# A transformer block on eight cores: attention's units two at a time, output banks copied by two engines

## What was changed

The list of events is now made for two units at a time: both scores, then the P times V of the two units that lie four and three behind, then the fill of both units. P has six places instead of four; its third pair of places takes over the SBUF of the buffer of normalized rows, so ScalarE's first exponential waits until all of these are transposed, and the first normalization after attention waits for the last P times V. At the end of a group VectorE copies bank 4 and ScalarE copies bank 5, each with a semaphore of its own; the steps of the division come one and three units later in the list. The diff:

```diff
--- before.py
+++ after.py
@@ -98,25 +98,30 @@
         total = sum(cost)
         todo = fill_of(c)
         done = 0.0
-        for i in range(PER_PAIR):
+        for i in range(0, PER_PAIR, 2):
             u = lo + i
-            done += cost[i]
+            done += cost[i] + cost[i + 1]
             yield ("score", u)
+            yield ("score", u + 1)
             if u >= 1 and is_diag(u - 1):
                 yield ("mask", u - 1)
-            if u >= 3:
+            if u >= 4:
+                yield ("av", u - 4)
                 yield ("av", u - 3)
                 if u - 3 in GROUP_END:
                     g = GROUP_END[u - 3]
                     yield ("fin", g)
-                    due.setdefault(u + 5, []).append(("recip", g))
-                    due.setdefault(u + 11, []).append(("scale", g))
+                    due.setdefault(u + 6, []).append(("recip", g))
+                    due.setdefault(u + 14, []).append(("scale", g))
+            if is_diag(u):
+                yield ("mask", u)
             for ev in due.pop(u, []):
                 yield ev
             while todo and todo[0][0] <= done / total + 1e-9:
                 yield todo.pop(0)[1]
-    yield ("mask", NU - 1) if is_diag(NU - 1) else ("none",)
-    for u in range(NU - 3, NU):
+    if is_diag(NU - 1):
+        yield ("mask", NU - 1)
+    for u in range(NU - 4, NU):
         yield ("av", u)
     yield ("fin", GROUP_END[NU - 1])
     left = [ev for u in sorted(due) for ev in due[u]]
@@ -216,8 +221,8 @@
     at = {}
     top = base
     for name, size in (("v", 49152), ("q", 32768), ("k", 8192), ("wqk", 12288), ("xt", 32768),
-                       ("wv", 8192), ("p", 8192), ("oab", 12288), ("r", 4096), ("q2", 8192),
-                       ("xs", 16384), ("xn", 4096), ("bv", 4096), ("bo", 4096), ("cst", 1280),
+                       ("wv", 8192), ("xn", 4096), ("p", 8192), ("oab", 12288), ("r", 4096), ("q2", 8192),
+                       ("xs", 16384), ("bv", 4096), ("bo", 4096), ("cst", 1280),
                        ("stg", 2048), ("junk", 2048), ("small", 2496)):
         at[name] = top
         top += size
@@ -232,7 +237,7 @@
     s_wqk = sbuf("s_wqk", 6144, BF16, "wqk")
     s_xt = sbuf("s_xt", 16384, BF16, "xt")
     s_wv = sbuf("s_wv", 4096, BF16, "wv")
-    s_p = sbuf("s_p", 4096, BF16, "p")
+    s_p = sbuf("s_p", 6144, BF16, "xn")
     s_oab = sbuf("s_oab", 3072, F32, "oab")
     s_r = sbuf("s_r", 1024, F32, "r")
     s_q2 = sbuf("s_q2", 4096, BF16, "q2")
@@ -339,7 +344,8 @@
     m_ex = sem("exp_out")
     m_mk = sem("mask_out")
     m_av = sem("av_pe")
-    m_oc = sem("o_copied")
+    m_oa = sem("o_a_copied")
+    m_ob = sem("o_b_copied")
     m_rc = sem("den_inv")
     m_on = sem("o_out")
 
@@ -389,7 +395,7 @@
         return s_wqk[:, 1024 * (c - 6):1024 * (c - 5)]
 
     def p_at(u):
-        return s_p[:, 1024 * (u % 4):1024 * (u % 4 + 1)]
+        return s_p[:, 1024 * (u % 6):1024 * (u % 6 + 1)]
 
     def oab(g, i):
         o = 1024 * (g % 3) + 512 * i
@@ -583,7 +589,7 @@
                     pe.wait_ge(m_vo, NJ)
                 for i in range(2):
                     if u in GROUP_BEGIN and g > 0:
-                        pe.wait_ge(m_oc, 2 * g - 1 + i)
+                        pe.wait_ge((m_oa, m_ob)[i], g)
                     elif u in GROUP_BEGIN:
                         claim(4 + i)
                     m = pe.matmul(bank(4 + i)[:, off:512], v_at(kt, c)[:, 64 * i:64 * i + 128],
@@ -612,8 +618,8 @@
 
                     for b in range(4):
                         bank_free[b] = (m_ex, NU)
-                    bank_free[4] = (m_oc, 2 * 32 - 1)
-                    bank_free[5] = (m_oc, 2 * 32)
+                    bank_free[4] = (m_oa, 32)
+                    bank_free[5] = (m_ob, 32)
                 b = (6 if j < 4 else 2 * (j % 2)) + h
                 if i == 0:
                     claim(b)
@@ -721,15 +727,22 @@
                 u = ev[1]
                 c, b, kt, off, w = UNITS[u]
                 act.wait_ge(m_sc, u + 1)
-                if u >= 4:
-                    act.wait_ge(m_av, u - 3)
+                if u >= 6:
+                    act.wait_ge(m_av, u - 5)
                 if u == 0:
-                    act.wait_ge(m_xn, NJ)
+                    act.wait_ge(m_xt, NJ)
                 if u % PER_PAIR == 0:
                     act.wait_ge(m_nb, c + 1)
                 src = two(2 * (u % 2)).rearrange("p (i n) -> p i n", i=2)[:, :, 0:w]
                 dst = p_at(u).rearrange("p (i n) -> p i n", i=2)[:, :, 0:w]
                 act.activation(dst, src, AF.Exp, bias=nB[:, c:c + 1], scale=QSCALE).then_inc(m_ex, 1)
+            elif ev[0] == "fin":
+                g = ev[1]
+                act.wait_ge(m_av, G_LAST[g] + 1)
+                if g >= 3:
+                    act.wait_ge(m_den[g % 3], 32 * (g // 3))
+                    act.wait_ge(m_on, 2 * (g - 2))
+                act.copy(oab(g, 1), bank(5)).then_inc(m_ob, 1)
             elif ev[0] == "bnd":
                 bound(ev[1])
             elif ev[0] == "sq":
@@ -743,6 +756,8 @@
                                accum_out=lncell(j, 11)).then_inc(m_sqs, 1)
             elif ev[0] == "yn":
                 j = ev[1]
+                if j == 0:
+                    act.wait_ge(m_av, NU)
                 act.wait_ge(m_rb, j + 1)
                 if j >= 2:
                     act.wait_ge(m_yt, j - 1)
@@ -882,8 +897,7 @@
                 if g >= 3:
                     v.wait_ge(m_den[g % 3], 32 * (g // 3))
                     v.wait_ge(m_on, 2 * (g - 2))
-                for i in range(2):
-                    v.tensor_copy(oab(g, i), bank(4 + i)).then_inc(m_oc, 1)
+                v.tensor_copy(oab(g, 0), bank(4)).then_inc(m_oa, 1)
             elif ev[0] == "recip":
                 g = ev[1]
                 v.wait_ge(m_dt[g % 2], 16 * (g // 2 + 1))
@@ -895,6 +909,7 @@
                 g = ev[1]
                 c, b = g // 4, g % 4
                 v.wait_ge(m_ib[g % 2], 32 * (g // 2 + 1))
+                v.wait_ge(m_ob, g + 1)
                 for i in range(2):
                     r = slice(64 * i, 64 * i + 64)
                     v.tensor_tensor(q_at(c)[r, 512 * b:512 * (b + 1)], oab(g, i)[r, :],
@@ -1102,8 +1117,9 @@
 
         def spread(g):
 
-            sp.wait_ge(m_oc, 2 * g + 2)
+            sp.wait_ge(m_oa, g + 1)
             sp.dma_start(dDen[g, 0:1, :], oab(g, 0)[64:65, :]).then_inc(m_den[g % 3], 16)
+            sp.wait_ge(m_ob, g + 1)
             sp.dma_start(dDen[g, 1:2, :], oab(g, 1)[0:1, :]).then_inc(m_den[g % 3], 16)
             sp.wait_ge(m_den[g % 3], 32 * (g // 3 + 1))
             if g >= 2:
```

## What the kernel has to compute

```python
def _L0_attn_ref(X, Wq, bq, Wk, bk, Wv, bv, Wo, bo):
    q = _split_heads(X @ Wq + bq)
    k = _split_heads(X @ Wk + bk)
    v = _split_heads(X @ Wv + bv)
    scores = jnp.einsum('bhqd,bhkd->bhqk', q, k) / jnp.sqrt(jnp.float32(HEAD_DIM))
    causal = jnp.tril(jnp.ones((s, s), dtype=bool))
    scores = jnp.where(causal[None, None], scores, jnp.float32(-jnp.inf))
    attn = jax.nn.softmax(scores, axis=-1)
    out = jnp.einsum('bhqk,bhkd->bhqd', attn, v)
    out = out.transpose(0, 2, 1, 3).reshape(b, s, d)
    return out @ Wo + bo

def _L0_ffn_ref(x, w_gate, w_up, w_down):
    gate = jnp.einsum('bsd,hd->bsh', x, wg)
    up = jnp.einsum('bsd,hd->bsh', x, wu)
    h = jax.nn.silu(gate) * up
    return jnp.einsum('bsh,dh->bsd', h, wd)

x = x + _layernorm(_L0_attn_ref(_layernorm(x, axis=-1), ...), axis=-1)
x = x + _layernorm(_L0_ffn_ref(_layernorm(x, axis=-1), ...), axis=-1)
```

## Where the time went without the edit

| what | value |
|---|---|
| time, median of 3 runs | 1119.22 us (1119.2 to 1119.58) |
| the profiled execution | 1118.94 us |
| its span on the slowest core | 1117.4 us (cores: 1112.9 to 1117.4) |
| mean granted TensorE clock of the cores | 0.976 to 0.982 |
| TensorE busy, whole span | 1011.8 us (91%) |
| ScalarE, VectorE busy, whole span | 480.7 us (43%), 410.6 us (37%) |
| TensorE, VectorE, ScalarE busy in 300 to 400 us | 86.52, 42.00, 68.05 us of 100 |
| TensorE busy in 720 to 1118 us | 385.85 us of 398 |

### Profiler output for the unedited kernel

The page is one execution under the profiler, slowest core; times in us unless marked ns, Lnnn a source line. Parts: engine busy times, 40 slices in busy tenths (PEclk is TensorE's granted clock), DMA queues, the critical chain, the costliest instruction groups (busy, mean ns, idle before and its releaser), DMA issues.

```text
span 1117.4 us, 15991 instructions; the slowest of 8 cores (1112.9 to 1117.4 us)
## 1 busy us (share of the span) xinstructions
PE 1011.8 (91%) x4855; PEld 413.5 (37%) x4952; DVE 410.6 (37%) x745; ACT 480.7 (43%) x554; POOL 210.8 (19%) x401
## 2 busy tenths in 40 slices
PE   3989889888988888877989999999999999999996
PEld 1433222322222222222344444444444444444442
DVE  3534354454434444443766512111111221222222
ACT  2747566656666767676665531111111111101101
POOL 3552111120202121220464410000000010101111
PEclk9899999999999999998999999999999999999999
DMA  9524101010130101141084245333333230132231
GB/s 232 170 40 69 36 21 39 11 39 11 30 68 25 36 30 30 31 159 32 11 208 161 83 82 92 60 59 59 59 57 57 39 57 1 57 113 101 89 113 57
DMA packets 35057, 76.06 MB, mean 68 GB/s; under 512 B 12768, under 2 KB 12896, under 8 KB 34720
## 3 DMA queue, kind: packets, MB, share of 16 engines
q0 software_dynamic: 11728, 35.66, 16.9%
q1 hardware_dynamic: 22816, 39.20, 10.7%
q10 hardware_dynamic: 432, 0.17, 0.1%
HBM read 87.33 MB, written 14.94 MB: 92 GB/s over the span
## 4 chain that ended last, share of the span: by engine, by line
PE 76%; DVE 7%; issue 5%; ACT 5%; DMA 4%; POOL 2%; SPq 0%; DVEq 0%; ACTq 0%; POOLq 0%
PE ps L672 15%; PE ps L648 14%; PE ps L655 14%; PE ps L589 9%; PE ps L470 8%; PE ps L569 6%; PE ps L626 4%; PE ps L458 4%; ACT s_p L732 4%; DVE s_oab L886 3%; DVE s_q L900 2%; DMA s_wv<-wv 1%; DMA s_r<-inv 1%; DVE s_small L785 1%; PE ps L510 1%
## 5 line engine op out<-in xcount | busy, mean ns | idle before, releaser
L732 ACT ACTIVATE s_p<-ps,s_small 128x1024 bf16<-128x1024 f32 (+1 forms) x320 | 307.9, 985 | 152.8 <-PE ps L569 149.1
L589 PE MATMUL ps<-s_p,s_v 128*128 128x512 bf16 (+3 forms) x617 | 176.8, 360 | 45.1 <-DVE s_oab L886 41.2
L648 PE MATMUL ps<-s_xt,s_gu 128*128 128x512 bf16 x754 | 180.0, 379 | 3.6 <-ACT s_stg L765 2.9
L655 PE MATMUL ps<-s_xt,s_gu 128*128 128x512 bf16 x751 | 180.0, 379 | 0.9
L672 PE MATMUL ps<-s_wd,s_h 128*128 128x512 bf16 x752 | 165.1, 379 | 0.8
L935 DVE TENSOR_TENSOR s_h<-s_stg,ps 128x512 bf16<-128x512 bf16 x96 | 66.1, 688 | 262.0 <-PE ps L655 238.5
L765 ACT ACTIVATE s_stg<-ps 128x512 bf16<-128x512 f32 x96 | 57.1, 595 | 240.7 <-PE ps L648 240.7
L470 PE MATMUL ps<-s_xt,s_wqk 128*128 128x512 bf16 x500 | 141.9, 387 | 0.7
L569 PE MATMUL ps<-s_q,s_k 64*128 64x512 bf16 (+3 forms) x640 | 118.3, 366 | 8.1 <-ACT s_p L732 5.9
L648 PEld LDWEIGHTS ps<-s_xt,s_gu 128*128 128x128 bf16 x768 | 75.0, 98 | 92.9 <-issue 3.2
L672 PEld LDWEIGHTS ps<-s_wd,s_h 128*128 128x128 bf16 x768 | 75.1, 98 | 90.6
(11 more groups left out here) (76 smaller groups left out, 656.5 us busy)
## 6 DMA issues: line engine op xcount, KB each, us to landing
s_gu<-wgu POOLq DMA_DIRECT2D x24, 512.0 KB, 5.3
s_xs<-x SPq DMA_DIRECT2D x16, 512.0 KB, 4.1
s_r<-inv SPq DMA_DIRECT2D x64, 128.0 KB, 2.9
y<-s_xs SPq DMA_DIRECT2D x16, 512.0 KB, 2.9
s_x<-x SPq DMA_DIRECT2D x12, 512.0 KB, 10.1
s_wd<-wd POOLq DMA_DIRECT2D x24, 256.0 KB, 5.8
s_wqk<-wqk POOLq DMA_DIRECT2D x8, 512.0 KB, 6.4
s_xb<-x POOLq DMA_DIRECT2D x8, 512.0 KB, 9.6
```

Source lines behind the costliest of these rows:

```text
L589: m = pe.matmul(bank(4 + i)[:, off:512], v_at(kt, c)[:, 64 * i:64 * i + 128], p_at(u)[:, 512 * i:512 * i + w], start=(u in GROUP_BEGIN), s ...
L648: m = pe.matmul(bank(bg), s_gu[:, 2048 * (hc % 4) + 128 * kc: 2048 * (hc % 4) + 128 * (kc + 1)], xt(si, kc, 0, 512), start=(kc == 0), stop ...
L655: m = pe.matmul(bank(bg + 1), s_gu[:, 2048 * (hc % 4) + 1024 + 128 * kc: 2048 * (hc % 4) + 1024 + 128 * (kc + 1)], xt(si, kc, 0, 512), sta ...
L732: act.activation(dst, src, AF.Exp, bias=nB[:, c:c + 1], scale=QSCALE).then_inc(m_ex, 1)
```

## Forecast, written ahead of the run

The prediction took TensorE's sequence to set the pace through attention. Fewer switches (22 us) plus hidden copy waits (32 us) minus 10 us given back made 44 us faster, about 1075 us, range 1056 to 1100.

## On the chip

New time over old: 0.9465, so faster.

The kernel takes 1059.42 us (median of 4 runs, 1058.93 to 1060.69) against 1119.4 us for the kernel before on the same chip; the ratio is 0.9465, 95% interval 0.9449 to 0.9481. The profiled execution took 1059.9 us, its spans 1050.7 to 1058.3 us.

What follows compares the result with a forecast made beforehand.

Steps and rivals of the forecast that it cites:

- Both gains: In attention: fewer switches between score and full-height matmuls, 22 us, and hidden waits for the bank copies, 32 us.
- the deduction: 10 us given back in attention, for ScalarE's copies and for second scores that wait for the exponential of the pair before.
- the waits: First P times V of each group waits for bank copies, 41.2 us; nearly all would hide, 32 us credited.
- the 1.3 us of waiting in a group: Wait of a group's first P times V, 32 groups, set against 1.27 us for both copies in a row on VectorE.
- Half as many switches to the scores: Visits to the 64-row scores fall from 320 to 160, at some 0.17 us each: 16 to 27 us, 22 credited.
- the second of two adjacent scores must wait for the exponential of the pair before: In attention, the second score of a pair waits for the earlier pair's last exponential; part of the 10 us deducted.
- ScalarE's 32 copies: Copies of some 0.65 us each that ScalarE takes over at group ends: 21 us, mostly into its slack.
- the last head pair above all: Where there is little fill, two exponentials (2.23 us) already set the pair's time; part of the 10 us deducted.
- The way to slower: Scores and exponentials alternate, 0.55 us showing in each of 160 pairs: 88 us against 54 saved; chance of slower 0.07.

## Review

### Why the prediction was right

The prediction was 44 us faster, and the kernel is 60 us faster: 1059.4 us, inside the range of 1056 to 1100 us near its lower end. Both gains that it named were there. One gain was missing and the deduction was too small; that these two errors partly cancel is luck.

**The main cause** is that TensorE no longer stands between the groups, the 4 to 16 units of one query block. There the first P times V of a group had to wait until the output banks of the last group were copied to SBUF, with only a narrow diagonal score and, in 25 of 31 places, two fill matmuls to do meanwhile. On one core this waiting fell from 38.8 to 2.8 us, and the time lost to a lower TensorE clock, which went with it, from 15.4 to 1.7 us: 49.7 of the 62.9 us by which attention became shorter there. The prediction credited 32 us for the waits; 36.0 went. By steps: the list in pairs, with the six places and the later division but neither adjacent scores nor split copies, took 1082.0 us, 37 us less than before; with the split copies too 1073.4 us; with adjacent scores as well 1059.4 us.

**The order of the work takes the waits away, more than the second engine.** With the copies split over two engines and the list left as it was, the kernel took 1101.5 us, and 32.3 us of waiting stayed. With the new list and VectorE copying both banks it took 1067.2 us, and 4.7 us of waiting stayed. With P times V four units behind in six places, but one unit at a time, it took 1101.4 us, and 33.2 us of waiting stayed.

**The order works in two ways, and the prediction named one.** It named the fill and the two scores that now stand between the groups. The other is that VectorE begins its copy sooner: on that core, before, 0.73 us after the last P times V on average and in 11 of 31 groups 1.35 us or more, as it was still busy with the division of an earlier group and with masks; after, 0.24 us on average. By an estimate from these means (31 times 0.49 us) that is some 15 of the 36.0 us. The prediction took the 1.3 us of waiting in a group for the 1.27 us of both copies in a row, and that these agree is chance: the second copy held TensorE for 0.22 us, the first for 0.35 to 2.06 us, by how late VectorE began. The change also puts the division's steps later in the list; no run moved them alone, so what is theirs and what is the pairs' is not shown.

**The missing term was the clock.** In the kernel before, TensorE's granted clock fell 8 to 10 times in attention on each core from full to half speed (2.4 to 1.2 GHz), and 15.3 to 18.8 us were lost by core. Apart from falls at the very start of attention, all falls of the eight cores in the first seven of the eight head pairs, 47, came within 2 us behind a wait of 1.5 us or more for the first copy with one for the second behind it. After, the clock fell once or not at all on seven cores and twice on one. The prediction said nothing of the clock, though 0.97 over 465 us is some 14 us, more than what it deducted. That the falls came from the waits is read from the traces: they come behind them, and became rare as the waits shrank; no run held the waits and changed the clock alone. The Trainium skill, in "TensorE: Matmul & The Clock Gate", Part 1, says that the gate gives an idle array 1.2 GHz and a busy one 2.4 GHz; the trace agrees in the levels, 1.00 and 0.50 but for stretches with a change in them.

**Half as many switches to the scores: the size was right.** The prediction read 0.17 us for each visit to the 64-row score matmuls from the timeline and credited 22 us. With P times V put back between the two scores of a pair, the 160 more visits cost 24.5 us once the changed waits are taken out, 0.15 us each. The Trainium skill, in "TensorEngine Tiling (Array Packing)", Tiling Modes, Key Properties, says that a change of the tiling mode drains the engine; the run fits this and gives the price of a visit, but does not tell a drain from a weight load that shows.

**What was given back was larger**: 10 us were deducted, and TensorE's waits for exponentials rose by 16.7 us, from 5.9 to 22.6. That the second of two adjacent scores must wait for the exponential of the pair before was foreseen and fits: with the scores of a pair apart the waits were 7.2 us. ScalarE's 32 copies hardly count: with VectorE copying both banks the waits were still 22.2 us. Against the prediction, the waits did not lie in the last head pair above all: 17.2 of the 22.6 us came before it.

The sum for that core: 36.0 + 13.7 + 24.5 - 16.7 = 57.5 of 62.9 us. The rest may be waits that the trace can't show: a full matmul's row lasts 0.38 us while eight in a row take 1.89, one every 0.216, so a wait under some 0.16 us looks like a busy engine. After attention the slowest core lost several us: its first feed-forward matmul came at 515.60 us, that of another core at 508.00, with two falls of the clock between on the former and none on the latter.

**The way to slower was real.** The prediction said that if scores and exponentials came to alternate, the time would end at about 1153 us. With four P places instead of six they did: each waited for the other in nearly every pair (ScalarE 175.1 us in total, TensorE 79.7 us), and the kernel took 1150.1 us. The two more places are what makes the pairwise order pay.

### What to carry to other kernels

Where an accumulator must be copied out before its next use, look at what stands between the last write and the next one on the critical engine, and at what the copying engine still has to do when the last write ends: work put there, and a copy that begins at once, hide nearly all of the latency, while a second engine for the copy spared only the part of the second bank here. When work is grouped to spare switches, the buffers between the engines must grow with the group, or the engines come to alternate: here two buffers decided between 60 us faster and 30 us slower. And look at long stands of TensorE twice, once as waiting and once by the clock of the stretch behind them.

### What was not expected of the hardware

A wait of 1.5 us or more (most often 1.59), followed by one of mostly 0.22 us, was often but not always followed by half the granted clock, at about 1.7 us lost for each fall, in a kernel whose TensorE was busy for 91% of the span. In the first seven head pairs of the kernel before, 47 of 80 such places on the eight cores had a fall behind them, and none of the 136 places with a shorter first wait had. With the copies split, where the second wait is gone, it was 1 of 80 waits of 1.5 us or more. What decides between two places with the same waits is not settled. The page's clock line in tenths shows nearly nothing of this; stretches of a few microseconds do.
